# Where the wide keys of the head attentions are written, and where their biases enter, in a 12-sublayer decoder

### What does this kernel compute?

```python
x = x + L1_xattn(_layernorm(x), ctx, ctx, mask, ...)
def proj(x, W, b):
    return (x @ W.T + b).reshape(B, -1, H, dk).transpose(0, 2, 1, 3)
q, k, v = proj(query, Wq, bq), proj(key, Wk, bk), proj(value, Wv, bv)
scores = jnp.einsum('bhqd,bhkd->bhqk', q, k) * dk ** -0.5
scores = jnp.where(mask[:, None, :, :] == 0, -1e9, scores)
x = jnp.einsum('bhqk,bhkd->bhqd', softmax(scores), v)      # then heads joined
return x @ Wo.T + bo
```

### Which lines change?

GpSimd's pass over the keys is gone. VectorE writes the wide keys straight from `own[u]`, one operation for each plane: (key + per-partition scalar) x block mask, where the scalar holds the key bias and a one in the spare rows. For the ReLU keys the operation is a maximum instead of the sum. The bias products go; the query biases enter in ScalarE's copies, one for each plane, where there are any (L1_xattn, L2_ffn). ScalarE no longer copies keys. VectorE starts after ScalarE's copy from the same bank, and the values' product (in cross attentions the transpose of the normed rows) waits for VectorE. The orders of all engines are new. (`head_of_two` gives way to `key_blocks`, a mask of four columns, and the ones that GpSimd wrote for layer 0 are not written.)

```diff
             def rope_values(self, u):
-                self.wait(k_ready[u])
+                self.seen.next(k_ready[u])
+                self.wait(expanded[u])
...
-            def planes(self, u, name, w, source, at, rows):
-                nc.tensor.matmul(own[u][:, at:at + 256], bias_rows(rows), block_ones_bf[:, at:at + 256],
-                                 start=True, stop=False)
+            def planes(self, u, weight, source, at):
                 for p in range(PLANES):
-                    last = nc.tensor.matmul(..., source[u][:, :], start=False, stop=(p == 1))
+                    last = nc.tensor.matmul(..., source[u][:, :], start=True, stop=True)
...
             def scores(self, u, mask=None, relative=False):
-                self.wait(expanded[u])
...
-            def cross_attention(self, u, name, rows, masks):
-                yield self.cross_keys_values(u, name, rows)
-                self.wait(v_ready[u])
-                self.seen.next(v_ready[u], -1)
+            def cross_attention(self, u, name, masks):
+                yield self.cross_keys_values(u, name)
+                self.wait(expanded[u])
                 yield self.norm_transpose(u)
...
+            def expand(self, u, bias=None, kind=ALU.add):
+                for p in range(PLANES):
+                    keys = own[u][:, None, 256 + p * 128:384 + p * 128]
+                    ins = nc.vector.scalar_tensor_tensor(
+                        out=by_head(kX[u][:, p * 256:p * 256 + 256], 2), in0=keys.to_broadcast([128, 2, SEQ]),
+                        scalar=field("spare_ones") if bias is None else field(bias)[:, p:p + 1],
+                        in1=key_blocks[:, 2 * p:2 * p + 2][:, :, None].to_broadcast([128, 2, SEQ]), op0=kind, op1=ALU.mult)
+                ins.then_inc(expanded[u], 1)
+                yield
+            def expand_own(self, u, bias=None):
+                self.wait(k_ready[u])
+                yield from self.expand(u, bias)
+            def expand_cross(self, u, bias=None, kind=ALU.add):
+                self.wait(v_ready[u])
+                yield from self.expand(u, bias, kind)
...
+            def queries(self, u, bias=None, kind=ACT.Copy):
+                if bias is None:
+                    return nc.scalar.activation(qk[u][:, 0:256], own[u][:, 0:256], kind)
+                for p in range(PLANES):
+                    last = nc.scalar.activation(plane(qk[u], p), plane(own[u], p), ACT.Identity,
+                                                bias=field(bias)[:, p:p + 1])
+                return last
-            def take_queries_keys(self, u):
+            def take_queries_keys(self, u, bias=None):
                 self.wait(qk_psum[u])
-                nc.scalar.copy(qk[u][:, :], own[u][:, :]).then_inc(k_ready[u], 1)
+                self.queries(u, bias).then_inc(k_ready[u], 1)
-            def take_cross_keys_values(self, u, kind=ACT.Copy):
+            def take_cross_values(self, u, kind=ACT.Copy):
                 self.wait(kv_psum[u])
-                nc.scalar.activation(qk[u][:, 256:512], own[u][:, 256:512], kind).then_inc(k_ready[u], 1)
                 self.value_heads(u, kind).then_inc(v_ready[u], 1)
...
-            def expand(self, u):                                  # GpSimd
-                self.wait(k_ready[u])
-                keys = qk[u][:, 256:512].rearrange("q (p k) -> q p k", p=PLANES)
-                nc.gpsimd.tensor_tensor(kX[u][:, :].rearrange("q (p j k) -> q p j k", p=PLANES, j=2),
-                                        keys[:, :, None, :].to_broadcast([128, PLANES, 2, SEQ]),
-                                        head_of_two[:, None, :, None].to_broadcast([128, PLANES, 2, SEQ]),
-                                        ALU.mult).then_inc(expanded[u], 1)
```

More of the change, by code:

```diff
@@ L63 @@
     "gpsimd":
-        "313120203102330330311002023111022212030311023212",
+        "1312320033133132211102220000331122030120",
     "tensor":
-        "102333113321031021302021030330330031031020313121033321201203220001231231011302302030122120313120"
-        "230132020120303120311210312210231200213231112222",
+        "302111331223112003132032032332332132131012313120333102012031030111230233102122331230211023100013"
+        "231023012123102100123230201230203102010202210000",
     "vector":
-        "310233113123230012103020213100333333030333320101020030330013130131112121100022230302222021112001"
-        "131302221012222213030120303030203030303303111112211111002122232322221122",
+        "230111331223121003310223120103302233333333333112021101331311113232123222220032311103101013213221"
+        "00220002012211000203030233203101333330131111022101112222332222002110000000002200",
     "scalar":
-        "1023313321010202333003011031313322020200311113032020221313210032020311122130202031311222",
+        "3211031230212300333223112131323300103111023222313123010032102130120123203320010110222000",
 }
@@ L75 @@
     "gpsimd":
-        "310320213301201233103210102233303011101302233120312130011020233323311123211000330011013322220230"
-        "3211223130103223100132120210201232012020",
+        "230203112031032031210320312010302303210233210001203331031222032311102102310310201203013321322013"
+        "11213212",
     "sync":
-        "33331101021020223333111100002222",
+        "00303203232121110000333322221111",
     "tensor":
-        "310233030230123012301213102313203102103213231331033103133013023103021021302321031212020233212011"
@@ L82 @@
[L82 to L86, removed]
@@ L87 @@
-        "320203022103201033230220023203202320230223032131203203112321301310231231133111111111121233012012"
-        "0120120120120120121100220200202020202020202020202020202020202200",
-    "vector":
[L90 to L101, removed]
@@ L102 @@
-    "scalar":
[L103 to L108, removed]
+        "201322023023023013123012301220320310302103103100301033023032003212303123201021223010130321132321"
@@ new lines @@
+        "312102012133101122130003030230301102032023030230312303301023121201203320312202130030212310231033"
+        "123010321010232232031212031321122101032120310101201100010233010303030303033032021032303023030230"
+        "302303023021300021320300302300032030232023120133320123023012031203123012312032013023123201312302"
+        "221303132130213202103212132312002131231312103132123211011120203031201101201201203100030131231032"
+        "021012310023102131010030112201330313030112110103233022112302232132323103112013232102013101230230"
@@ new lines @@
+        "012101023231120020212301201302110201102101201010203130210310301231032300331313333333313312312312"
+        "3123123123123123123233112122121212121212121212121212121212121122",
+    "vector":
+        "230122330020312120123203232020312203030310033211012011311300000033000000003030300030210203010332"
+        "323233333203030323202222223232323212120333222321111222321111111111111111211111100100333300000002"
+        "323220333303222203020300101211020000003030303032312110313133301333331322222230203021020202021222"
+        "202000333000333023102013103030301010133232121132121200211111122220100003030132323233320000002230"
+        "302021212102213111111130303333010101022031333330000002030303003023232222033333222221201333131313"
+        "131313302223203030322000010103222210230000000032221212122212121320201313311113332111203013230300"
+        "303131233000000000020010101113203010101111112221122000213031323323022122233323233313333333333312"
+        "333123010300112112111000202020012112122202120121232323232112020000022221020102020303032030300330"
+        "201111113010101111000301111111010001111303030131312120221300000030303333333332222220203013121120"
+        "000000101313131000301332123202020333230123212020232322222300002031213010101030303313300000121212"
+        "111111113320221232221020222313131023131311013131313332201212122221333031121313121010123333113333"
+        "333333331311111132222223111111222222311112223231122311112232123211111111212122222222121212121212"
+        "12121122",
@@ new lines @@
+    "scalar":
+        "230122030311222030303100103301320230232301212010301323132100221331122100033030011223030230233031"
+        "002121033221320013021223331012100022320113100000231301321202133030303021032020302303232303120132"
+        "130303203203200012321010313201021320233312003123012011210321303212221303132102301031232001231133"
+        "221321110020313010202100031313020011230213213000122133301110103022303211320202000331130122210110"
+        "230022010123310322001231013301310123103023021230123130013232312313311311322312312311231221312233"
+        "121122121212121212121122",
@@ L242, in decoder_program @@
         ident = field("ident")
-        head_of_four, head_of_two = field("head_of_four"), field("head_of_two")
+        head_of_four, key_blocks = field("head_of_four"), field("key_blocks")
         HSCALE = HDIM ** -0.5
@@ L554, in rope_values @@
             def rope_values(self, u):
-                self.wait(k_ready[u])
+                self.seen.next(k_ready[u])
```

(110 more changed lines are left out.)

4 lines of the change are left out of this document (removed).

### What did one profiled run look like?

The page is one execution under the profiler, slowest core; times in us unless marked ns, Lnnn a source line. Parts: engine busy times, 40 slices in busy tenths (PEclk is TensorE's granted clock), DMA queues, the critical chain, the costliest instruction groups (busy, mean ns, idle before and its releaser), DMA issues. The chain is left out here.

```text
span 1787.6 us, 31479 instructions
## 1 busy us (share of the span) xinstructions
PE 1353.8 (76%) x12479; PEld 956.9 (54%) x12479; DVE 1011.3 (57%) x2954; ACT 834.2 (47%) x1551; POOL 375.1 (21%) x706
## 2 busy tenths in 40 slices
PE   2488688378668679988688787867777998768878
PEld 0155455244455357755466674445445776546567
DVE  8646345645466655456677423545755546667642
ACT  0035544423433866434557722343476643465772
POOL 5623323021111211211221102111221121122100
PEclk9899799668888779999889796867968999988979
DMA  8000000001620000032400000261000003230000
GB/s 292 0 1 1 2 1 1 0 1 31 158 49 1 1 1 1 19 72 62 93 2 2 1 6 4 46 158 33 1 1 1 1 19 76 66 84 1 1 1 7
DMA packets 72376, 58.14 MB, mean 33 GB/s; under 512 B 2874, under 2 KB 70722, under 8 KB 71874
## 3 DMA queue, kind: packets, MB, share of 16 engines
q1 hardware_dynamic: 71794, 55.95, 12.3%
q10 hardware_dynamic: 432, 0.11, 0.0%
HBM read 29.72 MB, written 26.21 MB: 31 GB/s over the span
## 5 line engine op out<-in xcount | busy, mean ns | idle before, releaser
L1400 ACT ACTIVATE sx<-core 128x1024 f32<-128x1024 f32 x160 | 157.3, 1022 | 222.6 <-PE core L665 186.1
L1142 DVE SCALAR_TENSOR_TENSOR x<-own,gate,x 128x128 f32<-128x128 f32 x384 | 132.1, 348 | 160.3 <-PE own L820 119.5
L1622 POOL TENSOR_SCALAR rs<-mv 128x1 f32<-128x1 f32 x192 | 43.5, 227 | 790.6 <-DVE mv L999 790.4
L1031 DVE TENSOR_REDUCE nmax<-core 128x16 f32<-128x2048 f32 x64 | 146.6, 2291 | 87.4 <-PE core L632 86.8
L820 PE MATMUL own<-later,pT 128*128 128x128 f32 x1024 | 149.8, 296 | 31.0 <-ACT pT L1434 30.4
L820 PEld LDWEIGHTS own<-later,pT 128*128 128x128 f32 x1024 | 134.7, 205 | 48.2 <-ACT pT L1434 43.9
L684 PE MATMUL own<-sx,v 128*32 128x128 f32 x3072 | 131.7, 303 | 31.9 <-ACT sx L1400 30.2
L812 PEld LDWEIGHTS own<-xnT,later 128*128 128x128 f32 x1024 | 150.1, 211 | 5.3
L812 PE MATMUL own<-xnT,later 128*128 128x128 f32 x1024 | 149.1, 293 | 0.0
L1434 ACT ACTIVATE pT<-own 128x512 f32<-128x512 f32 x128 | 76.4, 598 | 123.7 <-PE own L812 122.9
L684 PEld LDWEIGHTS own<-sx,v 128*32 128x32 f32 x3072 | 82.9, 119 | 79.7 <-ACT sx L1400 43.2
(11 more groups left out here) (296 smaller groups left out, 2739.8 us busy)
## 6 DMA issues: line engine op xcount, KB each, us to landing
shift<-sx SPq DMA_DIRECT2D x64, 384.0 KB, 4.7
pT<-shift SPq DMA_DIRECT2D x64, 256.0 KB, 4.2
later<-in_later SPq DMA_DIRECT2D x1, 7207.5 KB, 25.1
prep_pack<-in_prep SPq DMA_DIRECT2D x1, 1284.0 KB
out<-x_all SPq DMA_DIRECT2D x16, 64.0 KB, 1.9
biases<-in_biases SPq DMA_DIRECT2D x1, 1008.0 KB, 6.8
first<-in_first SPq DMA_DIRECT2D x1, 924.0 KB
part_rows<-part ACTq DMA_DIRECT2D x3, 36.0 KB, 11.1
```

The lines of the kernel that those rows point to most:

```text
L1031: nc.vector.tensor_reduce(spare_columns(nmax[u]), core[:, :].rearrange("q (g p j k) -> q g p j k", g=4, p=PLANES, j=2), AX, ALU.max, negat ...
L1142: return nc.vector.scalar_tensor_tensor(out=x[u][:, :], in0=y, scalar=gate[u][:, e:e + 1], in1=x[u][:, :], op0=ALU.mult, op1=ALU.add)
L1400: nc.scalar.activation(halves_of(sx[u])[:, half], halves_of(core)[:, half], ACT.Exp, scale=HSCALE)\
```

### How long did it take before?

| | before |
|---|---|
| median of 3 runs | 1787.34 us (1782.82 to 1789.22) |
| profiled execution, its own time | 1789.38 us |
| span of its profile | 1787.6 us |
| mean granted TensorE clock | 0.857 |
| PE, time busy from 1500 to 1700 us | 156.57 us of 200 |
| DVE, time busy from 1500 to 1700 us | 135.02 us of 200 |
| ScalarE copy of 128x512 from a bank to qk (L1363) | 587 ns, x32 |
| VectorE maximum over core (L1031) | 2291 ns, x64 |

### What was predicted before the run?

The prediction took TensorE, with the turns on the shared banks, to bound the kernel where the change acts. Its terms, -19 - 3 + 12, made about -10 us: 1777 us, between 1748 and 1805.

### Faster or slower?

Change in run time: +0.91%.

The changed kernel takes 1801.33 us (median of 4 runs, 1797.88 to 1804.85), the kernel before 1785.08 us beside it: 1.0091 of it (95% interval 1.0053 to 1.013), slower by about 16 us. The profiled execution of the changed kernel has a span of 1796.1 us.

A forecast was written before the change was run, and what follows sets the result against it.

The forecast's parts named there:

- the values' product or the transpose now waits behind it; four lanes should cover most of that.: In a lane's path, 0.96 us of VectorE replace 1.04 of GpSimd; other lanes mostly cover the new wait, given no price.
- The new orders can move the time by some ten us either way.: Orders of all engines: they may shift the time by some ten us either way; nothing entered the sum.
- The bias products, -19 us: On TensorE: all 112 bias products go, 33.9 us of work, of which about 19 us come off the end.
- The weight by the chain of waits, 22 of 39: TensorE has 22 of the 39% of the span that the chain names; its saved work counts by that share.
- ScalarE, -3 us: Key copies go, second query copies come: net 12 to 15 us less ScalarE work, about 3 counted by 8/39.
- VectorE's work, 480 ns each and +12 us: VectorE gets 160 new operations, estimated 480 ns each, 77 us in all; weighted by 6/39 they cost 12 us.
- The way to the slower side that the prediction named: VectorE's passes delay row maxima, banks are held longer, transposes wait: about 1807 us; slower by over 0.5% had chance 0.23.
- The GpSimd pass brings nothing by itself.: GpSimd's key pass, 1.04 us 80 times: TensorE waited only 0.3 us for it, so removing it alone gains nothing.

### Why was the prediction wrong?

It forecast 1777 us, 10 us faster, between 1748 and 1805. The kernel came out 16 us slower, at 1801 us. The size lay in the range, the direction was wrong.

**The main cause.** The changed kernel loses its 16 us at one wait that its new orders bring: TensorE stands ahead of the relative attention's scores until the transfers that shift their position scores have come back, 33.0 us in all against 0.6 before. With these transfers cut to an eighth in both kernels the changed one was only 2.3 us slower. The wait belongs in the main to the orders: in the new orders the old work, too, waited 23 us there and took 1825 us against 1784. But the old orders do not suit the new work either. VectorE now reads the keys from the lane's own bank, and the program lets TensorE write that bank again only afterwards. In the orders of the kernel before the changed work took 1834 us (1829 without its slowest run); TensorE stood idle 47.7 us, waiting for VectorE ahead of the values' products and the transposes. With VectorE reading the keys from ScalarE's copy instead, in the same orders and with the bias products and key copies of before, it took 1792 us. The new orders leave 6.3 us of that wait. So they hide one wait and bring another; that they could not do the one without the other is not shown.

**The step that failed: "the values' product or the transpose now waits behind it; four lanes should cover most of that."** It got no price. In the old orders the lanes did not cover it: 47.7 us of waiting. In the kernel as changed most of it is covered, but only by other orders, which is the next step. A lane's own path does trade 1.04 us of GpSimd for 0.87 of VectorE, about as the prediction had it, but that compares the wrong things. The GpSimd pass ran beside the values' product and the transpose and was needed only ahead of the scores. The VectorE pass stands ahead of them, and VectorE has other work in front of it, so that single waits were up to 2.7 us. As TensorE takes its work in one fixed order, the other lanes do not cover such a wait: they stand behind it.

**The other step that failed: "The new orders can move the time by some ten us either way."** It entered the sum as nothing and was far too small: the new orders alone cost the old work 41 us, and they take 28 to 33 us off the new work. The prediction priced the work at the waits of before and had no term for the wait at the shift's transfers, 33.0 us in the end.

**The bias products, -19 us.** Right in direction and too large. 128 such products put back as dead work in the changed kernel, 16 more than the change removed, cost about 10 us. What failed is the price that was weighted, 33.9 us: the row adds up the products' durations, but the 128, 40.0 us by their row, raised TensorE's busy time by only 14.2 us, and in layers 1 to 3, where all the products stood, the change lowered it by 15.7. The weight by the chain of waits, 22 of 39, is borne out as far as one pair of profiles can: it gives 8 us of 14.2, and the span grew by 8.8. The products were priced only in the new orders.

**ScalarE, -3 us.** Its busy time fell by 11.0 us (834.2 to 823.2), a little less than the 12 to 15 of the estimate. No run shows what that is worth at the end.

**VectorE's work, 480 ns each and +12 us.** The size of the operation was right (474 and 477 ns), and the price nearly so: VectorE in GpSimd's place, without the bank, cost 8 us (1792 against 1784; 5 to 12 by its interval). The way to the slower side that the prediction named had this work delay the row maxima as its main part, for 1807 us, a time above its own range; that was nearly the right number, but mostly for a reason that the runs refute, with the transposes' wait named only beside it.

**The GpSimd pass brings nothing by itself.** Nothing speaks against it: TensorE had waited 0.3 us for it. No run took it away alone.

**Layer 0** became faster, 246 to 236 us, but not by the sum of the prediction: no bias product stood in it. Neither half of the change gives this alone: in the new orders the old work took 250 us there, and the changed work in the old orders, where TensorE waits 21 us for VectorE in this layer, was slower as well, at least 256. With both, 1.1 us of that wait is left. No transfer of the shift stands in this layer to be exposed. About 2 of the 10 us are the clock of that one execution: in the run with the bias products put back, which is the same program in layer 0, the granted clock was 0.93 there instead of 0.96, and the layer took 238 us.

**On the rule for the banks.** The Trainium skill, "PSUM — Partial Sum Buffer", section "PSUM bank collisions raise a hardware error", says that two engines that are at the same time on one bank and the same quarter of its partitions are not arbitrated: the collision raises an error, and readers mostly get wrong data. Reads by two engines are included, and so are accesses to disjoint columns. By that rule the wait can't simply be dropped, though the values' product writes columns 0 to 127 and VectorE reads 256 to 511, as both use all 128 partitions. The kernels here all keep the engines apart, so no run shows a collision; what keeping TensorE's writes and VectorE's read apart costs is, in the orders of before, the 47.7 us of waiting above.

**What stays open.** Whether another order could hide both waits. All four pairs of work and order were run, but only two orders, and none was searched for here. Of the 41 us that the new orders cost the old work, the transfers' wait is 23; a wait for ScalarE in the mixture's sublayer grew by 15.5 us (9.8 to 25.3), and this was not tested. With the short transfers the changed kernel still has 15.3 us more of idle time than the kernel before, which takes back the 14.6 us of work that it is spared; what makes it up was not isolated. Of the 37 to 42 us between the changed work and VectorE reading the copy, the bias products and the second query copies are not told apart from the wait; without the products, which only the faster of the two carries, the gap would be larger still, and the wait is the part that the trace shows.

### What carries over to other kernels?

When a reader of a PSUM bank moves from one engine to another, list every write to that bank that must now wait for it, and price that wait on the writer's queue, not on the lane's own path: a pass that was off the path costs nothing only as long as nobody waits for the place it reads. Where engines run a fixed order, a change of work and a change of order should each be run alone, since here they cost 46 to 50 and 41 us apart and 16 together. A row's sum of durations is not what its removal frees: here products of 40.0 us by their row added 14.2 us of busy time. A longer wait at a long transfer is not seen from the arithmetic that changed at all.

### What did the runs show of the hardware?

A short transfer saves less than its bytes: with an eighth of the data the shift's transfers landed in 2.0 and 2.1 us instead of 4.8 and 4.3 (page of the profile, DMA issues: kilobytes each, then us to landing; first either kernel with the cut, then the changed kernel as it is).

```profile
shift<-sx SPq DMA_DIRECT2D x64, 48.0 KB, 2.0
pT<-shift SPq DMA_DIRECT2D x64, 32.0 KB, 2.1
```

```profile
shift<-sx SPq DMA_DIRECT2D x64, 384.0 KB, 4.8
pT<-shift SPq DMA_DIRECT2D x64, 256.0 KB, 4.3
```

The Trainium skill, "DMA: Bandwidth & Descriptors", section "Anatomy of one DMA — SWDGE (gpsimd) path", gives a fixed part of about 2.0 us for each DMA of GpSimd's path. The transfers here are issued from SyncE, another path. The 2.0 and 2.1 us of the cut ones lie at that figure, but the full ones do not follow the page's fit, 2.0 us and the bytes at 436 GB/s: an estimate by it gives 2.9 and 2.6 us for them, against 4.8 and 4.3 measured.

Of VectorE's small operations some became shorter when GpSimd had less to do: one on 128x8 of `gate` took 326 ns before (L1139) and 244 after (L1153), and 225 ns with VectorE in GpSimd's place in nearly the old orders. But with GpSimd's passes kept and only the orders new it took 244 ns as well, so the amount of GpSimd's work does not explain it, and no run isolates what does.
